# Convolution and gate tiles dealt anew over the four chunk steps of a Mamba2 layer

**Profile.** The page is one execution under the profiler, slowest core; times in us unless marked ns, Lnnn a source line. Parts: engine busy times, 40 slices in busy tenths (PEclk is TensorE's granted clock), DMA queues, the critical chain, the costliest instruction groups (busy, mean ns, idle before and its releaser), DMA issues. The chain is left out here.

```text
span 1805.3 us, 26833 instructions
## 1 busy us (share of the span) xinstructions
PE 1747.2 (97%) x10160; PEld 1390.8 (77%) x10160; DVE 1344.3 (74%) x1624; ACT 1122.1 (62%) x1466; POOL 888.5 (49%) x643
## 2 busy tenths in 40 slices
PE   7889999999999999899999999999999999999998
PEld 6668888887878787778888887878787877786583
DVE  4688888888888988788888888888888888563212
ACT  4776757676766666676757676776667676551120
POOL 3345555554555656355555454555655454453140
PEclk9999999999999999999999999999999999999999
DMA  4733535344534435344635353434435353533130
GB/s 140 245 110 104 173 105 173 106 159 115 156 100 148 128 115 169 106 144 128 208 106 173 100 162 105 157 110 133 146 115 162 110 159 100 162 84 99 30 91 24
DMA packets 166528, 233.00 MB, mean 129 GB/s; under 512 B 26272, under 2 KB 98592, under 8 KB 166144
## 3 DMA queue, kind: packets, MB, share of 16 engines
q1 hardware_dynamic: 166400, 231.28, 42.0%
HBM read 224.94 MB, written 6.29 MB: 128 GB/s over the span
## 5 line engine op out<-in xcount | busy, mean ns | idle before, releaser
L1096 PE MATMUL ring<-hid,w 128*128 128x512 f32 (+1 forms) x3984 | 966.7, 397 | 12.2 <-DVE hid L1024 4.9
L1096 PEld LDWEIGHTS ring<-hid,w 128*128 128x128 f32 (+1 forms) x3984 | 740.6, 189 | 185.7 <-issue 26.8
L509 POOL TENSOR_TENSOR w<-w_room,w 128x512 fp32r<-128x512 f32 (+1 forms) x332 | 424.6, 1287 | 476.0 <-ACT w L616 474.9
L784 DVE SCALAR_TENSOR_TENSOR cacc<-ring,cpar,cacc 128x511 f32<-128x511 f32 (+2 forms) x480 | 358.8, 748 | 223.3 <-ACT cacc L626 210.8
L626 ACT ACTIVATE cacc<-ring,cpar 128x512 f32<-128x512 f32 x160 | 123.8, 774 | 215.9 <-PE ring L1096 209.2
L616 ACT ACTIVATE w<-w_room 128x512 fp32r<-128x512 f32 (+1 forms) x332 | 203.9, 620 | 13.1 <-DMA w_room<-w_pieces 6.4
L694 ACT ACTIVATE E<-E 128x1024 f32<-128x1024 f32 x128 | 135.3, 1057 | 99.8 <-DVE E L867 99.2
L634 ACT ACTIVATE xc<-cacc 128x512 f32<-128x512 f32 x160 | 101.0, 631 | 117.9 <-DVE cacc L784 117.7
L867 DVE TENSOR_TENSOR E<-E,pM 128x1024 f32<-128x1024 f32 x128 | 155.1, 1212 | 1.7
L545 POOL TENSOR_TENSOR yhl<-y,yhl 128x1024 fp32r<-128x1024 f32 x64 | 153.4, 2397 | 0.0
L875 DVE TENSOR_TENSOR E<-E,pM 128x1024 f32<-128x1024 f32 x128 | 149.8, 1211 | 0.0
(11 more groups left out here) (103 smaller groups left out, 2062.5 us busy)
## 6 DMA issues: line engine op xcount, KB each, us to landing
w_room<-w_pieces SPq DMA_DIRECT2D x288, 256.0 KB, 3.0
E<-cs_rows SPq DMA_DIRECT2D x128, 512.0 KB, 4.7
wo_room<-w_out SPq DMA_DIRECT2D x64, 512.0 KB, 5.6
ecsb<-ecs_rows SPq DMA_DIRECT2D x96, 256.0 KB, 4.4
w_room<-ffn_gate SPq DMA_DIRECT2D x20, 256.0 KB, 3.2
w_room<-ffn_up SPq DMA_DIRECT2D x20, 256.0 KB, 3.2
wo_room<-hid_t SPq DMA_DIRECT2D x2, 1024.0 KB, 6.1
acc<-hid_rows SPq DMA_DIRECT2D x8, 256.0 KB, 3.8
```

The costliest lines, as they stand in the source:

```text
L509: pool.tensor_tensor(w[:, k, 1, :, 0:r], w_room[:, k, 1, :, 0:r], w[:, k, 0, :, 0:r].bitcast(F32), ALU.subtract).then_inc(w_lo, 1)
L784: dve.scalar_tensor_tensor(out=o, in0=bank(job)[:, 0:S - d], scalar=cpar[:, u % 2, t, TAPS - 1 - d:TAPS - d], in1=o, op0=ALU.mult, op1=ALU ...
L1096: mm = pe.matmul(bank(job)[0:r, :], w[:, wslot(job), x, k, 0:r], hid[:, v, k, :], start=(i == 0), stop=(i == len(passes) - 1))
```

**Starting point.**

| | us |
|---|---|
| median of the runs | 1807.91 |
| the profiled execution's own time | 1807.14 |
| its span | 1805.3 |
| TensorE matmul busy | 1747.2 (97%) |
| VectorE busy | 1344.3 (74%) |
| ScalarE busy | 1122.1 (62%) |
| GpSimd busy | 888.5 (49%) |
| TensorE idle for the scores (L1252 behind L875), in 16 waits | 15.5 |
| one convolution tap on VectorE (L784), mean | 0.748 |
| the tap on ScalarE (L626), mean | 0.774 |
| Silu of a convolution tile on ScalarE (L634), mean | 0.631 |

**Task.**

```python
proj = hidden_states @ in_proj_w.T                     # gate | x, B, C | dt
gate, xBC, dt = jnp.split(proj, [INTER, INTER + CONV_DIM], axis=-1)
xBC = silu(causal_depthwise_conv(xBC, conv_w, taps=4) + conv_b)
x, Bm, Cm = jnp.split(xBC, [INTER, INTER + NG * SS], axis=-1)
# y: scan in chunks of 128 tokens
#   cs = cumsum(dt * A); scores = (C B^T) * exp(cs_l - cs_s), lower triangle
#   Y = scores @ (x dt) + exp(cs) * (C @ state) + x * D;  state = state * exp(cs_last) + B^T (decay x dt)
yg = y * silu(gate)
yg = yg * rsqrt(mean(yg**2, over each group) + EPS) * norm_w
x = layernorm(x + yg @ out_proj_w.T)
x = layernorm(x + (silu(x @ W_gate.T) * (x @ W_up.T)) @ W_down.T)
```

**Modification.** The same 18 jobs are dealt anew, and in another order of tiles. "|" stands where the output projection of the step before comes:

| step | before | after |
|---|---|---|
| first | c0 g0 c1 \| g1 c2 | c0 c1 g0 \| c2 g1 |
| second | c3 g2 g3 g4 \| | g2 g3 g4 g5 \| |
| third | c4 g5 c5 \| g6 c6 | c3 g6 c4 \| c5 |
| fourth | c7 g7 c8 \| c9 | c6 c7 c8 \| c9 g7 |

In step 27, the last that uses the first half's input, the fourth and fifth job both stand in j[3], ahead of the output projection.

```diff
             if u + 1 < U:
-                c = [[0, 1, 2], [3], [4, 5, 6], [7, 8, 9]][q]
-                g = [[0, 1], [2, 3, 4], [5, 6], [7]][q]
-                if q == 1:
-                    kinds = [("c", c[0]), ("g", g[0]), ("g", g[1]), ("g", g[2])]
-                elif q == CPB - 1:
-                    kinds = [("c", c[0]), ("g", g[0]), ("c", c[1]), ("c", c[2])]
-                else:
-                    kinds = [("c", c[0]), ("g", g[0]), ("c", c[1]), ("g", g[1]), ("c", c[2])]
+                kinds = [[("c", 0), ("c", 1), ("g", 0), ("c", 2), ("g", 1)],
+                         [("g", 2), ("g", 3), ("g", 4), ("g", 5)],
+                         [("c", 3), ("g", 6), ("c", 4), ("c", 5)],
+                         [("c", 6), ("c", 7), ("c", 8), ("c", 9), ("g", 7)]][q]
                 parts = [[(k, u + 1, t)] for k, t in kinds]
+                if n == CPB * (G - 1) - 1:
+                    return parts[:3] + [parts[3] + parts[4], []]
                 return parts + [[]] * (5 - len(parts))
```

**Forecast.** The prediction took TensorE to bound the kernel, busy for 1747.2 of 1805.3 us. It summed 1807.9 + 28 (fourth step) + 7 (first step) = 1843 us, range 1831 to 1850.

**After the run.** Slower: a run takes 2.3% more time than it did.

The changed kernel takes 1849.69 us (median of 5 runs, 1849.2 to 1850.62) against 1808.0 us for the kernel before, also the median of 5 runs: 41.7 us more, ratio 1.023 with a 95% interval of 1.0216 to 1.0244. The profiled execution spans 1847.4 us, against 1805.3.

A forecast was written before the change was run, and what follows sets the result against it.

The forecast's parts named there:

- The fourth step: Second-place convolution tile queued ahead of VectorE's reduction of the squares: new TensorE wait of 2.0 us, 14 times, 28 us.
- The first step: Convolution tile moved ahead of VectorE's reduction of the squares: estimated TensorE wait of 0.5 us, 14 times, 7 us.
- The second step: Convolution tile taken out: no gain expected, the 0.98 us score-product wait stays, VectorE only waits longer for the state product.
- The third step: Loses one job that had about 5 us of slack behind it: no wait.
- Only idle time can move: Whole kernel: TensorE, busy for 1747.2 of 1805.3 us, has unchanged work, so only its idle time can move.
- The other side: Second step's wait vanishes, both reductions stay hidden behind TensorE: about 1794 us; chance of faster by over 0.2%: 0.05.

**Why the prediction was right, and which term was mis-sized.**

The forecast was 1843 us, in a range of 1831 to 1850, and slower with a chance of 0.91; 1849.7 us was measured, only 0.3 us below the top of the range.

**The main cause.** In the fourth and the first step a convolution tile now stands in the second place, and its three taps run in VectorE's queue ahead of the reduction of the squares, for which TensorE waits before the output projection. With the reduction alone moved ahead of that tile, and the new dealing kept, the kernel took 1805.7 us instead of 1849.7. Not the number of tiles does it: the old dealing, with only the second and third job of the fourth step exchanged, has three convolution tiles there as before, and took 1852.6 us.

**The fourth step, right.** Forecast were 2.0 us in 14 of 15 units, 28 us: 0.3 us of slack against 2.3 us of taps. The wait shows as 1.83 us, the step grew by 2.1 us beyond the job that moved in, and putting the reduction first in this step alone gave back 29.8 us. ScalarE had squared y by 959.54 us, when the reduction's input was there, and VectorE began it at 964.50, behind the addition and the taps. The Trainium skill (TensorE: Matmul & The Clock Gate, "Architectural detail: the array is 16× 32×32, not 1× 128×128") says that VectorE's queue is strictly first in, first out; the trace agrees, with 5 us between the two.

**The first step, mis-sized.** Here the forecast was 0.5 us a unit, 7 us: a figure that no row gave. The order of work was foreseen, ScalarE rounding and squaring y and applying a Silu before the tile's own tap. It shows in the kernel after, on ScalarE (L632 is the Silu, L624 the tap):

```profile
983.96 1.05 ACT L684 ACTIVATE yhl<-y 128x1024 fp32r<-128x1024 f32 x1
984.91 1.01 ACT L687 ACTIVATE pB<-y 128x1024 f32<-128x1024 f32 x1
986.00 0.63 ACT L632 ACTIVATE xc<-cacc 128x512 f32<-128x512 f32 x1
986.53 0.76 ACT L624 ACTIVATE cacc<-ring,cpar 128x512 f32<-128x512 f32 x1
```

and on VectorE:

```profile
987.33 2.32 DVE L782 SCALAR_TENSOR_TENSOR cacc<-ring,cpar,cacc 128x511 f32<-128x511 f32 x3 [0.97 <-ACT cacc L624]
989.56 1.22 DVE L880 TENSOR_REDUCE red<-pB 128x128 f32<-128x1024 f32 x1
```

VectorE idles 0.97 us for the tap, and the reduction ends at 990.78. TensorE's wait shows as 0.62 us in 13 of the 14 units, the step grows by 0.9, and with the reduction put first in the fourth step alone the kernel took 14.2 us more than with it first in every step. So the term was half of what was measured. Of the 6.7 us by which the forecast was low, it makes about 7.2 and the fourth step 1.8; 2.2 us go the other way, since with the reduction ahead of the tile everywhere the new dealing is that much faster than the old.

**The second step, right.** The forecast was no gain from taking the convolution tile out, since the wait there is set by the state product and about 10 us of VectorE's queue behind it. The wait stayed at 0.98 us, and VectorE's idle time ahead of the state addition grew from 0.50 to 2.45 us. With one exponent instruction moved from behind the addition into that idle time, 14 of the 16 waits vanished in the changed kernel; in the old one they fell from 15.5 to 6.3 us, and the time by 9.1 us to 1798.6. So the tile's removal bought idle time that nothing used.

**The third step, right.** A job fewer brought no wait: 23.22 us, all of it busy.

**Only idle time can move, not quite.** TensorE is the bottleneck, as said, but its busy time moved as well: from 1747.2 to 1754.8 us, 7.6 of the 42 us. Behind a wait its first instruction takes 0.38 us for 0.28, and the overlap of 0.16 us with the matmuls ahead is gone.

**The clock, luck.** The forecast had no term for TensorE's clock. Its mean was 0.993 of full speed in the changed kernel and 0.992 before, so it cost nothing. But with waits of the same length in the fourth steps, the old dealing with two jobs exchanged (mean 0.982) lost 19 us by it, and the changed kernel with one exponent instruction moved (0.986) lost 13. A loss of 13 us would have made about 1863 us, an estimate from these runs, outside the range.

**The other side.** For a time near 1794 us the second step's wait had to vanish and both reductions to stay hidden. Neither happened.

**What to carry to other kernels.**

When jobs are dealt over the steps of a loop, count per place, not only per step: look in each in-order queue for the instruction that the bottleneck engine asks for next, and for what the new job puts ahead of it. An engine relieved in a step gains nothing for the bottleneck if it then waits for the bottleneck's own product; follow the queue from that product on, and shorten what stands behind it. What is moved into idle time should be checked against the other engines' work at that time.

**What the runs showed of the hardware.**

- **Waits can cost more than their length, by the clock.** Behind waits of 1.8 to 2.0 us TensorE's granted clock fell to 0.5 (1.2 GHz) in 9 of 14 fourth steps of the old dealing with two jobs exchanged, 1.7 us lost each time, and matmuls took 774 ns instead of 389. The changed kernel has waits of the same length (and one of 2.51 us) and no such stretch behind them; with one exponent instruction moved, which leaves these 14 waits as they are, it has nine. TensorE's busy time was 20.8 us more than before in the first of these kernels, and 12.2 us more than in the changed kernel in the last. What decides whether a wait brings the clock down was not found out; it stays open. The drop of the clock is the reason why removing 14 us of waits from the changed kernel gave 2.7 us.
- **VectorE and GpSimd slow each other.** A VectorE instruction with two tensors in SBUF took 1.42 to 1.77 us beside a GpSimd instruction, and 0.74 us alone; GpSimd's 1.26 us for the low part of a weight piece became 1.73. GpSimd's instruction before those, beside the first of VectorE's for 0.9 us, kept its 2.40 us. An exponent instruction with one operand in PSUM, moved to the same place, stayed at 1.2 us. The Trainium skill (SBUF — State Buffer, "Who interferes with whom") states that a VectorE instruction with both inputs in SBUF contends with GpSimd's reads; these runs agree, with those numbers.
